# The units' product and copy moved across a block boundary, and SiLU's table loaded earlier

## The chip, the cores and the metric

The program runs on the eight cores of one Trainium2 chip, each core on one batch element. Each core has five engines that run their own instruction streams and meet by semaphores: PE (TensorE, matrix products), ACT (ScalarE, functions and copies), DVE (VectorE), POOL (GpSimd) and SP (SyncE, which here issues the DMAs). The time of a run is that of its slowest core, in microseconds (us) on the device.

## The reference, cut to what matters

Three layers follow each other, each with a residual and a layer norm: a gated linear attention, a cross attention to a context, and a feed-forward with three-valued weights. The change lies at the start of the last:

```python
x = _layernorm(x + attn(x, ...))
x = _layernorm(x + cross_attn(x, ctx_512, ...))
# feed-forward
xq = activation_quant(rms_norm(x))   # s = 127 / max|x| by row; clip(round(s*x)) / s
g = silu(xq @ sign(W_g).T)           # 512 -> 2048
u = xq @ sign(W_u).T
x = _layernorm(x + (g * u) @ sign(W_d).T)
```

The kernel keeps the rounded numbers as whole numbers, and multiplies by the row's unit (1/s, with the norm's root in it) afterwards. That unit belongs to a token. In the products of the third layer the tokens lie along the free dimension, so the unit of each token has to stand in every partition: a tile of 128 x 256 in which all rows are alike, `unit_rows`. It is made by a product of a matrix of ones with a diagonal that holds the units.

## The kernel before

Each core holds its 256 tokens in two tiles of 128 (NT = 2), and 512 features in four (DC = 4). The program has three blocks, one for each layer. Within a block each engine has its own list of instructions; layers 1 and 2 take theirs from tables that set the order by hand, and the tail of layer 2 and all of layer 3 are written out in order. Between blocks every engine drains and meets the others at a barrier (line 1380 is the end of layer 2's block); no engine starts the next block before all have arrived.

The tail of layer 2, after the last output product:

- DVE measures the rows, ACT subtracts the mean, DVE finds the largest value of each row, scales and rounds (lines 1673 to 1689).
- PE meanwhile runs 22 products without a use, `keep_warm` (line 190).
- ACT takes the rounded tiles to 16 bits, `xq` (line 1609), PE transposes them (line 1531), and DVE and ACT each copy one half of the result to `xqT` (lines 1696 and 1611).
- DVE puts the units on a diagonal, `qr` (line 1693), PE multiplies it by the ones (line 1536), and ACT copies the result to `unit_rows` (line 1613), the last instruction of the block on ACT.

Layer 3 works on eight pairs of hidden tiles. For each pair PE makes gate and up products (`up`, line 1765), DVE multiplies the gate by `unit_rows` to `ga` (line 1796), ACT applies SiLU (line 1826), DVE multiplies by the up product to `pf` (line 1801), ACT rounds it to `ph` (line 1830), POOL makes the rest `pl` (line 1839), and PE multiplies both by the down weights (`down`, line 1776). On PE the down product of a pair stands behind the up stage two pairs later (LAG = 2). ACT also turns the down weights of each pair from 8 bits to 32 (line 1824), ahead of the pair's SiLU. ACT evaluates functions from a table that has to be loaded; the compiler places the load ahead of the first ACTIVATE that needs another table. Copies need none of their own.

Of the kernel before, what the change touches and what calls it, by code (L numbers as in the profile page):

```python
# [7 lines left out]
ACT = mybir.ActivationFunctionType  # L8
# [5 lines left out]
P = 128  # L14
CORES = 8
T, D = 256, 512
ROWS = T
NT = ROWS // P
# [284 lines left out]
def layer1(e, a):  # L303
    nc = e.nc
    ctx = ExitStack()
    with ctx:
        sb = lambda name, shape, dt=F32: e.sb(name, shape, dt, ctx)
        S = e.sem
# [38 lines left out]
        tf, yl = sb("tf", [P, 2, HG, P], F16), sb("yl", [P, 2, HG, P], F16)  # L347
# [4 lines left out]
        w0, w, st = sb("w0", [P, HG, P]), sb("w", [P, HG, P]), sb("st", [P, HG, P])  # L352
# [9 lines left out]
        norm = RowNorm(e, 0, 1e-5, ctx)  # L362

        l_xT, l_32, l_16, l_x, l_ctx = (S(n) for n in "l_xT l_32 l_16 l_x l_ctx".split())
        p_ba, d_pre, a_pre, p_G = S("p_ba"), S("d_pre"), S("a_pre"), S("p_G")
        d_x, a_ss = S("d_x"), S("a_ss")

# [13 lines left out]
        d_r, d_w, d_tk, d_tq, d_o, d_onT, d_rope, p_kr, a_kr, p_kv,  a_kv = (  # L381
            S(n) for n in "d_r d_w d_tk d_tq d_o d_onT d_rope p_kr a_kr p_kv a_kv".split())
        d_wl, l_wba = S("d_wl"), S("l_wba")
        d_mask, a_ssk, d_busy, d_bg = S("d_mask"), S("a_ssk"), S("d_busy"), S("d_bg")
        g_bg, g_qsq, g_db, g_mi, g_mask, g_kd, d_r16, g_r1, g_on = (
            S(n) for n in "g_bg g_qsq g_db g_mi g_mask g_kd d_r16 g_r1 g_on".split())

# [35 lines left out]

        def low_made(eng, n):

            eng.wait_ge(*((g_wl, n) if n else (d_wl, 1)))

        def tile_split(eng, n):

# [7 lines left out]
        with nc.Block() as block:  # L437
# [63 lines left out]
            def _(pe):  # L501
# [7 lines left out]
                def gate_(n):  # L509

                    if n == 0:
                        pe.wait_ge(d_busy, 1)
                        stay_busy(10)
                        pe.wait_ge(l_xT, 16)
                        pe.wait_ge(l_wba, 16)
                        for t in range(NT):
                            for k in range(DC):
                                ins = pe.matmul(B[0][:, t * 32:(t + 1) * 32], xT[:, k, t * P:(t + 1) * P], wba[:, k, :],
                                                start=(k == 0), stop=(k == DC - 1))
                        ins.then_inc(p_ba, 1)  # L520
                        stay_busy(0)
                    if n == 3:
                        pe.wait_ge(d_pre, 9)
                        pe.wait_ge(l_32, 16)
                        pe.matmul(B[1][:, 0:NT * HV], upto, gate, start=True, stop=True).then_inc(p_G, 1)
                        pe.matmul(B[2][:, 0:NT * HV], after, gate, start=True, stop=True).then_inc(p_G, 1)
                    if n == 4:
                        pe.wait_ge(l_16, 16)
                        pe.wait_ge(a_pre, 6)
# [480 lines left out]
            def _(dve):  # L1010
# [188 lines left out]
                        dve.tensor_tensor(turned_to(xl, t, half), turned(t, half), turned_to(xh, t, half).bitcast(F32),  # L1199
                                          ALU.subtract).then_inc(e.x_low, 1)  # L1200

                dve.memset(yl[:, 0], 1.0).then_inc(d_busy, 1)
                dve.wait_ge(a_xh, 1)
                dve.tensor_tensor(xl, xT, xh.bitcast(F32), ALU.subtract).then_inc(d_xl, 1)
                dve.wait_ge(a_wh, 1)
# [100 lines left out]
def layer2(e, a):  # L1306
    nc, S, B = e.nc, e.sem, e.bank
    ctx = ExitStack()
    with ctx:
# [26 lines left out]
        xq = sb("xq", [P, NT, D], F16)  # L1336
        lT, ll = two("lT", [P, 2, T], F32R), two("ll", [P, 2, T], F32R)

        l_c = S("l_c")
        l_wq2, l_wr2, l_wo2 = (e.weights_in[n:n + 2] for n in range(0, 6, 2))  # L1340
        l_wk2 = e.weights_in[6]
        BEFORE = e.loaded_before
# [2 lines left out]
        q_A, a_A, d_A, q_B, d_B, g_rope, q_C, a_C, q_D, d_mx, a_D, d_rs, d_D, q_E, a_E, q_F, a_F, d_F, q_G = (  # L1345
            S("m_" + n) for n in "q_A a_A d_A q_B d_B g_rope q_C a_C q_D d_mx a_D d_rs d_D q_E a_E q_F a_F d_F q_G".split())
        a_sg = S("f_a_sg")
        d_mm, a_y, d_q, a_xq, p_xt, g_root, d_unit, p_unit = (
            S("f_" + n) for n in "d_mm a_y d_q a_xq p_xt g_root d_unit p_unit".split())
        SCALED, WHOLE = NT + 2, 2 * NT + 2  # L1350
        ROOTS = 5
        MAGIC = 12582912.0
        l_st = e.weights_in[7:10]
# [26 lines left out]
        with nc.Block() as block:  # L1380
# [41 lines left out]
            def _(pe):  # L1422
# [105 lines left out]
                for t in range(NT):  # L1528
                    pe.wait_ge(a_xq, t + 1)
                    for k in range(DC):  # L1530
                        ins = pe.transpose(bB[k // 2].bitcast(F16)[:, (k % 2 * NT + t) * P:(k % 2 * NT + t + 1) * P],
                                           xq[:, t, k * P:(k + 1) * P], e.ident16)
                        if t == NT - 1 and k % 2:
                            ins.then_inc(p_xt, 1)
                pe.wait_ge(d_unit, 2)
                pe.matmul(bC[:, 0:T], e.ones, qr, start=True, stop=True).then_inc(p_unit, 1)

            @block.scalar
            def _(act):
# [67 lines left out]
                for t in range(NT):  # L1607
                    act.wait_ge(d_q, WHOLE + t + 1)
                    act.activation(xq[:, t, :], centred[:, t, :], ACT.Copy, bias=-MAGIC).then_inc(a_xq, 1)
                act.wait_ge(p_xt, 2)  # L1610
                act.activation(e.xqT[:, 2:4, :].rearrange("p k t -> p (k t)"), bB[1].bitcast(F16)[:, 0:2 * T], ACT.Copy)
                act.wait_ge(p_unit, 1)
                act.activation(e.unit_rows, bC[:, 0:T], ACT.Copy)

            @block.vector
            def _(dve):
# [6 lines left out]
                def rope(u, j):  # L1623
                    n = 3 * u + j
                    dve.wait_ge(q_B, n + 1)
                    if u >= 1:
                        dve.wait_ge(q_C, u)

                    src = bB[n % 2].rearrange("p (h t) -> p h t", h=2)
                    over = lambda table, rows: table[rows, j, :].unsqueeze(1).broadcast_to([rows.stop - rows.start, 2, T])  # L1630
                    whole, low, high = slice(0, P), slice(0, HR), slice(HR, P)
                    if n == 0:
                        dve.wait_ge(l_c, 32)
                    dve.tensor_tensor(rot[:, j], src, over(cosq, whole), ALU.mult).then_inc(d_B, 1)  # L1634
                    for rows, partners in ((whole, whole),) if j < 2 else ((low, high), (high, low)):
                        dve.tensor_tensor(rot2[partners, (1, 0, 2)[j]], src[rows], over(sinq, rows), ALU.mult).then_inc(d_B, 1)  # L1636
# [49 lines left out]
                for t in range(NT):  # L1686
# [3 lines left out]
                dve.wait_ge(g_root, ROOTS)  # L1690
                dve.tensor_tensor(e.unit, amax, roots, ALU.mult).then_inc(d_unit, 1)
                dve.wait_ge(d_unit, 1)
                dve.tensor_tensor(qr.rearrange("p (t n) -> p t n", t=NT), e.ident.unsqueeze(1).broadcast_to([P, NT, P]),
                                  e.unit.unsqueeze(2).broadcast_to([P, NT, P]), ALU.mult).then_inc(d_unit, 1)
                dve.wait_ge(p_xt, 1)
                dve.tensor_copy(e.xqT[:, 0:2, :].rearrange("p k t -> p (k t)"), bB[0].bitcast(F16)[:, 0:2 * T])
# [40 lines left out]
def layer3(e, a, out):  # L1737
    nc, S, B = e.nc, e.sem, e.bank
    ctx = ExitStack()
    with ctx:  # L1740
# [8 lines left out]
        pl = [sb(f"pl{i}", [P, 2, T], F32R) for i in range(2)]  # L1749
        yt = sb("yt", [P, NT, D])  # L1750
        norm = RowNorm(e, 2, 1e-5, ctx)
        h_g, h_u, d_ga, a_ga, d_pf, a_ph, g_pl, d_pl, h_y, d_y = (
            S("h_" + n) for n in "h_g h_u d_ga a_ga d_pf a_ph g_pl d_pl h_y d_y".split())
        LAG = 2
        pairs = lambda x: x.rearrange("p (f t) -> p f t", f=2)
        with nc.Block() as block:  # L1756
            @block.tensor
            def _(pe):
                def up(n):
                    for w, bank, s, used in ((wg, B[n % 2], h_g, d_ga), (wu, B[2 + n % 2], h_u, d_pf)):  # L1760
                        if n >= 2:
                            pe.wait_ge(used, n - 1)
                        for f in range(2):
                            for k in range(DC):
                                ins = pe.matmul(bank[:, f * T:(f + 1) * T], w[:, k, (2 * n + f) * P:(2 * n + f + 1) * P],  # L1765
                                                xqT[:, k, :], start=(k == 0), stop=(k == DC - 1))
                        ins.then_inc(s, 1)

                def down(n):
                    pe.wait_ge(g_pl, n + 1)  # L1770
                    if n == NP - 1:
                        pe.wait_ge(d_pl, 1)
                    for c in range(NT):
                        for f in range(2):
                            for part in (ph, pl):
                                ins = pe.matmul(B[4 + c], part[n % 2][:, f, c * P:(c + 1) * P], wd[:, 2 * n + f, :],  # L1776
                                                start=(n == 0 and f == 0 and part is ph),
                                                stop=(n == NP - 1 and f == 1 and part is pl))
                        if c == NT - 1 or n == NP - 1:
                            ins.then_inc(h_y, 1)  # L1780

                for n in range(NP + LAG):
                    if n < NP:
                        up(n)
                    if n >= LAG:
                        down(n - LAG)

            @block.vector
            def _(dve):
                units = e.unit_rows.unsqueeze(1).broadcast_to([P, 2, T])  # L1790
                for n in range(NP):
                    i2 = n % 2
                    dve.wait_ge(h_g, n + 1)
                    if n >= 2:
                        dve.wait_ge(d_pf, n - 1)
                    dve.tensor_tensor(ga[i2], pairs(B[i2]), units, ALU.mult).then_inc(d_ga, 1)
                    dve.wait_ge(h_u, n + 1)
                    dve.wait_ge(a_ga, n + 1)
                    if n >= 2:
                        dve.wait_ge(g_pl, n - 1)  # L1800
                    dve.tensor_tensor(pf[i2], ga[i2], pairs(B[2 + i2]), ALU.mult).then_inc(d_pf, 1)  # L1801
                    if n in (1, 2):

                        t = n - 1
                        e.input_norm.apply(dve, B[6 + t], xacc[:, t, :], t)
# [14 lines left out]
            @block.scalar  # L1820
            def _(act):
                for n in range(NP):

                    act.activation(wd[:, 2 * n:2 * n + 2, :], e.wd[:, 2 * n:2 * n + 2, :], ACT.Copy)  # L1824
                    act.wait_ge(d_ga, n + 1)
                    act.activation(ga[n % 2], ga[n % 2], ACT.Silu).then_inc(a_ga, 1)  # L1826
                    act.wait_ge(d_pf, n + 1)
                    if n >= 2:
                        act.wait_ge(h_y, n - 1)
                    act.activation(ph[n % 2], pf[n % 2], ACT.Copy).then_inc(a_ph, 1)  # L1830
# [66 lines left out]
```

## Time and profile before

| | us |
|---|---|
| three runs | 397.99, 399.88, 400.44 (median 399.88) |
| profiled execution, time | 399.11 |
| profiled execution, span of core 5 | 397.3 |
| spans of the cores | 393.7 to 397.3 |
| PE busy in the span | 369.1 |
| ACT busy in the span | 233.6 |

The span runs from the first to the last instruction of a core; the time of the execution is a little longer. Times inside the trace count from the span's start. A releaser in square brackets is what ended an engine's idle time; PEq is the sequencer of PE, which stands for the barrier here. In rows that gather several instructions (x8) the duration is that from the first start to the last end.

### The profile page before, as it was taken

How to read it: one execution, taken by the hardware profiler on the slowest of the kernel's cores; microseconds unless marked ns; L12 is line 12 of the kernel's file. 1: busy time of each engine (PE TensorE's matmuls, PEld its weight loads, DVE VectorE, ACT ScalarE, POOL GpSimd, SP SyncE). 2: the span in 40 equal slices, each digit the busy share in tenths (PEclk: the TensorE clock that was granted, in tenths of full speed). 3: DMA queues.
4: the chain of work that ended last, by engine and by line, in shares of the span. 5: the costliest groups of instructions: out<-in, count | busy, mean ns of one | idle time of the engine just before them, and what ended most of it. 6: DMA issues, size and time to landing. Idle time of an engine off the chain costs nothing. (4 is left out here: it accounts for less than half of the span.)

```text
span 397.3 us, 7805 instructions; the slowest of 8 cores (393.7 to 397.3 us)
## 1 busy us (share of the span) xinstructions
PE 369.1 (93%) x3017; PEld 294.5 (74%) x3017; DVE 239.3 (60%) x477; ACT 233.6 (59%) x496; POOL 249.1 (63%) x215
## 2 busy tenths in 40 slices
PE   6799888999999999999999988799999999998993
PEld 3788777899679977896569547678887887656881
DVE  1566895298775778555542355657855668454534
ACT  2669357844758435765335422768767757657750
POOL 0277789768897989769414712787956957231432
PEclk9589999999999999999999999899999999999998
DMA  7999040720033000042009709995999396500001
GB/s 156 323 302 277 25 158 2 200 107 2 0 102 114 2 2 2 0 135 81 0 2 270 233 4 217 332 241 162 148 267 268 86 250 138 157 13 1 2 0 53
DMA packets 11701, 48.04 MB, mean 121 GB/s; under 512 B 1296, under 2 KB 1808, under 8 KB 9872
## 3 DMA queue, kind: packets, MB, share of 16 engines
q1 hardware_dynamic: 11664, 47.54, 42.7%
q8 instruction: 24, 0.39, 0.4%
q14 instruction: 13, 0.11, 0.1%
HBM read 47.01 MB, written 0.52 MB: 120 GB/s over the span
## 5 line engine op out<-in xcount | busy, mean ns | idle before, releaser
L1221 POOL TENSOR_TENSOR w_low<-wp,w_high 128x512 fp32r<-128x512 f32 x31 | 40.1, 1309 | 23.8 <-ACT w_high L892 23.6
L574 PE MATMUL bank<-xh,w_high 128*128 128x256 f32 x192 | 43.5, 323 | 4.3 <-ACT w_high L892 3.4
L1721 POOL TENSOR_TENSOR rot<-rot 128x1024 f32<-128x1024 f32 (+1 forms) x16 | 29.3, 1840 | 28.5 <-DVE rot L1636 28.5
L574 PE MATMUL bank<-xl,w_high 128*128 128x256 f32 x192 | 37.1, 289 | 0.0
L574 PE MATMUL bank<-xh,w_low 128*128 128x256 f32 x192 | 37.0, 289 | 0.0
L574 PEld LDWEIGHTS bank<-xh,w_high 128*128 128x128 f32 x192 | 29.9, 200 | 5.8 <-issue 3.9
L817 PE MATMUL bank<-wo,at 128*128 128x512 f32 x64 | 33.9, 622 | 0.0
L1221 POOL TENSOR_TENSOR w_low<-wz,w_high 128x512 fp32r<-128x512 f32 x16 | 20.4, 1279 | 18.7 <-ACT w_high L892 18.7
L574 PEld LDWEIGHTS bank<-xl,w_high 128*128 128x128 f32 x192 | 29.9, 198 | 0.0
L574 PEld LDWEIGHTS bank<-xh,w_low 128*128 128x128 f32 x192 | 29.8, 198 | 0.0
L1634 DVE TENSOR_TENSOR rot<-bank,cosq 128x512 f32<-128x512 f32 x24 | 16.5, 686 | 17.3 <-PE bank L1459 15.7
L1070 DVE SCALAR_TENSOR_TENSOR yv<-bank,pack,yv 128x255 f32<-128x255 f32 (+2 forms) x48 | 22.7, 477 | 3.1 <-ACT yv L901 2.6
L670 PEld LDWEIGHTS bank<-tc,mneg 128*128 128x128 f16 x448 | 16.2, 96 | 11.2 <-DVE tc L1106 6.0
L1106 DVE TENSOR_TENSOR tc<-bank,pack 128x128 f16<-128x128 f32 x56 | 16.1, 288 | 13.7 <-PE bank L670 13.3
L892 ACT ACTIVATE w_high<-wp 128x512 fp32r<-128x512 f32 x32 | 19.1, 622 | 7.4 <-DMA wp<-in_W_qkv 5.1
L1839 POOL TENSOR_TENSOR pl<-pf,ph 128x512 fp32r<-128x512 f32 (+1 forms) x8 | 9.9, 1238 | 20.9 <-ACT ph L1830 20.9
L1636 DVE TENSOR_TENSOR rot<-bank,sinq 128x512 f32<-128x512 f32 (+1 forms) x32 | 21.9, 685 | 0.5
L670 PE MATMUL bank<-tc,mneg 128*128 128x16 f16 x448 | 19.9, 170 | 2.2 <-DVE tc L1106 2.1
L901 ACT ACTIVATE yv<-bank,pack 128x256 f32<-128x256 f32 x16 | 7.6, 474 | 23.9 <-PE bank L574 23.9
L1584 ACT ACTIVATE bank<-bank,mx 128x256 f32<-128x256 f32 x32 | 14.3, 446 | 8.6 <-DVE mx L1643 8.6
L1439 PE MATMUL bank<-xh,w_high 128*128 128x256 f32 x64 | 18.1, 283 | 1.1 <-PEq L437 1.1
L1257 POOL TENSOR_TENSOR mneg<-m,pack 128x512 f16<-128x512 f32 x16 | 18.3, 1161 | 0.0
(292 smaller groups left out, 1106.2 us busy)
## 6 DMA issues: line engine op xcount, KB each, us to landing
wp<-in_W_qkv SPq DMA_DIRECT2D x8, 512.0 KB, 12.6
wp<-in_W_qkv SPq DMA_DIRECT2D x4, 1024.0 KB, 13.3
wz<-in_W_z SPq DMA_DIRECT2D x4, 1024.0 KB, 8.6
wo<-in_W_out SPq DMA_DIRECT2D x4, 1024.0 KB, 8.6
wkq<-in_w_kc_q SPq DMA_DIRECT2D x4, 768.0 KB, 11.7
wkv<-in_WgT SPq DMA_DIRECT2D x6, 512.0 KB, 9.8
wp<-in_WqT SPq DMA_DIRECT2D x6, 512.0 KB, 9.6
wkv<-in_WuT SPq DMA_DIRECT2D x5, 512.0 KB, 8.5
```

The lines of the kernel that those rows point to most:

```text
L574: ins = pe.matmul(bank, w[:, k, :], x[:, k, :], start=(k == 0 and part == 0), stop=(k == DC - 1 and part == 2))
L670: ins = pe.matmul(FC[:, u * BLK:(u + 1) * BLK], mneg[0][:, u // HG, u % HG, :], unit16[:, u, :] if n == 0 else tc[:, u, :], start=not last ...
L817: ins = pe.matmul((Y, Z)[c], onT[q][:, c, h, :], wo[:, h, :], start=(h == 0), stop=(h == HG - 1))
L892: act.activation(wh[n % RING], raw_tile(n), ACT.Copy).then_inc(a_wh, 1)
L1070: dve.scalar_tensor_tensor(y[:, back:T], B[6 + c % 2][:, 0:T - back], cw[:, f, c, 3 - back:4 - back], y[:, back:T], ALU.mult, ALU.add).the ...
L1106: dve.tensor_tensor(tc, FC[:, 0:2 * HG * BLK].rearrange("p (h t) -> p h t", t=BLK), unit16, ALU.add).then_inc(d_j, 1)
L1221: pool.tensor_tensor(wl[n % RING], raw_tile(n), wh[n % RING].bitcast(F32), ALU.subtract).then_inc(g_wl, 1)
L1257: pool.tensor_tensor(mneg[l][:, c], m[:, c], every(masks16[:, l, :]), ALU.mult).then_inc(g_mask, 1)
L1439: ins = pe.matmul(bA[:, h * T:(h + 1) * T], w[:, h, k, :], x[:, k, :], start=(k == 0 and s == 0), stop=(k == DC - 1 and s == 2))
L1634: dve.tensor_tensor(rot[:, j], src, over(cosq, whole), ALU.mult).then_inc(d_B, 1)
L1636: dve.tensor_tensor(rot2[partners, (1, 0, 2)[j]], src[rows], over(sinq, rows), ALU.mult).then_inc(d_B, 1)
L1721: pool.tensor_tensor(rot[:, tiles], rot[:, tiles], rot2[:, tiles], ALU.add).then_inc(g_rope, 1)
```

## The change

Five edits, of which two move work:

- The product with the ones leaves the end of layer 2 and stands in layer 3 between the first four and the next four gate products of the first pair; ACT's copy to `unit_rows` stands behind the first copy of down weights, and DVE's first product waits for it with a semaphore of its own. The product goes to bank 5.
- ACT gets an ACTIVATE with SiLU on a tile of 128 x 4 whose result nobody reads, between its two roundings to `xq` and its copy to `xqT`.
- The diagonal is written to the first quarter of `ctx_rows` instead of `qr`.
- The tables of the rotation count on the semaphore `l_ctx` of five older loads (80 + 32) instead of one of their own.
- The flag of the first memset counts on `d_wl` instead of a semaphore of its own.

```diff
-        l_c = S("l_c")
+        l_c, TABLES = e.l_ctx, 80 + 32
...
-                pe.wait_ge(d_unit, 2)
-                pe.matmul(bC[:, 0:T], e.ones, qr, start=True, stop=True).then_inc(p_unit, 1)
...
+                act.activation(sm, mx, ACT.Silu)
                 act.wait_ge(p_xt, 2)
                 act.activation(e.xqT[:, 2:4, :].rearrange("p k t -> p (k t)"), bB[1].bitcast(F16)[:, 0:2 * T], ACT.Copy)
-                act.wait_ge(p_unit, 1)
-                act.activation(e.unit_rows, bC[:, 0:T], ACT.Copy)
...
-                        dve.wait_ge(l_c, 32)
+                        dve.wait_ge(l_c, TABLES)
...
-                dve.tensor_tensor(qr.rearrange("p (t n) -> p t n", t=NT), e.ident.unsqueeze(1).broadcast_to([P, NT, P]),
+                dve.tensor_tensor(e.unit_diagonal, e.ident.unsqueeze(1).broadcast_to([P, NT, P]),
                                   e.unit.unsqueeze(2).broadcast_to([P, NT, P]), ALU.mult).then_inc(d_unit, 1)
...
                             for k in range(DC):
                                 ins = pe.matmul(bank[:, f * T:(f + 1) * T], w[:, k, (2 * n + f) * P:(2 * n + f + 1) * P],
                                                 xqT[:, k, :], start=(k == 0), stop=(k == DC - 1))
+                            if n == 0 and f == 0 and w is wg:
+
+                                pe.wait_ge(e.units_ready, 2)
+                                pe.matmul(B[5][:, 0:T], e.ones, e.unit_diagonal, start=True, stop=True).then_inc(h_unit, 1)
                         ins.then_inc(s, 1)
...
+                    if n == 0:
+                        dve.wait_ge(a_unit, 1)
                     dve.wait_ge(h_g, n + 1)
...
                     act.activation(wd[:, 2 * n:2 * n + 2, :], e.wd[:, 2 * n:2 * n + 2, :], ACT.Copy)
+                    if n == 0:
+                        act.wait_ge(h_unit, 1)
+                        act.activation(e.unit_rows, B[5][:, 0:T], ACT.Copy).then_inc(a_unit, 1)
                     act.wait_ge(d_ga, n + 1)
                     act.activation(ga[n % 2], ga[n % 2], ACT.Silu).then_inc(a_ga, 1)
```

ACT at the joint of layers 2 and 3, before. `wd<-wd` is the copy of the down weights, `ga<-ga` is SiLU, and the two branches are the end of one block and the start of the next:

```order
L1609 ACTIVATE xq<-rot 128x512 [waits f_d_q] x2
L1611 ACTIVATE xqT<-bank 128x512 [waits f_p_xt]
L1613 ACTIVATE unit_rows<-bank 128x256 [waits f_p_unit]
L1380 UNCONDITIONAL_BRANCH
L1820 UNCONDITIONAL_BRANCH [waits barrier_Pool_Activation_PE_DVE_SP_release]
L1824 ACTIVATE wd<-wd 128x1024
L1826 ACT_TABLE_LOAD
L1826 ACTIVATE ga<-ga 128x512 [waits h_d_ga]
```

The same stretch of ACT in the changed kernel, where `sm<-mx` is the added SiLU:

```order
L1609 ACTIVATE xq<-rot 128x512 [waits f_d_q] x2
L1610 ACT_TABLE_LOAD
L1610 ACTIVATE sm<-mx 128x4
L1612 ACTIVATE xqT<-bank 128x512 [waits f_p_xt]
L1382 UNCONDITIONAL_BRANCH
L1826 UNCONDITIONAL_BRANCH [waits barrier_Pool_Activation_PE_DVE_SP_release]
L1830 ACTIVATE wd<-wd 128x1024
L1833 ACTIVATE unit_rows<-bank 128x256 [waits h_h_unit]
L1835 ACTIVATE ga<-ga 128x512 [waits h_d_ga]
```

The load has moved ahead of the transposed copy and of the barrier, and the copy to `unit_rows` behind both.

PE at the same joint, before. `bank<-pack,xq` are the transposes, `bank<-qr,ones` is the product with the ones:

```order
L1531 MATMUL bank<-pack,xq 128x128 [waits f_a_xq]
L1531 MATMUL bank<-pack,xq 128x128 x3
L1536 MATMUL bank<-qr,ones 128x256 [waits f_d_unit]
L1380 UNCONDITIONAL_BRANCH
L1757 UNCONDITIONAL_BRANCH [waits barrier_Pool_Activation_PE_DVE_SP_release]
L1765 MATMUL bank<-xqT,wg 128x256 x8
L1765 MATMUL bank<-xqT,wu 128x256 x8
```

And PE in the changed kernel:

```order
L1533 MATMUL bank<-pack,xq 128x128 [waits f_a_xq]
L1533 MATMUL bank<-pack,xq 128x128 x3
L1382 UNCONDITIONAL_BRANCH
L1757 UNCONDITIONAL_BRANCH [waits barrier_Pool_Activation_PE_DVE_SP_release]
L1765 MATMUL bank<-xqT,wg 128x256 x4
L1770 MATMUL bank<-ctx_rows,ones 128x256 [waits f_d_unit]
L1765 MATMUL bank<-xqT,wg 128x256 x4
L1765 MATMUL bank<-xqT,wu 128x256 x8
```

PE's last work in layer 2 is now the transposes, and the product with the ones stands inside the first group of gate products.

## Rows read from the trace of the kernel before

**Rows 1.** The page's first part: busy us, share of the span, instructions.

```profile
PE 369.1 (93%) x3017; PEld 294.5 (74%) x3017; DVE 239.3 (60%) x477; ACT 233.6 (59%) x496; POOL 249.1 (63%) x215
```

**Rows 2.** Cores: us from first to last instruction, mean granted clock.

```profile
core 3: 393.7 us, clock 0.988
core 4: 396.6 us, clock 0.980
core 5: 397.3 us, clock 0.976
```

**Rows 3.** Chain of waits, core 5: start us, us, engine, tile written, line.

```profile
361.83 1.28 ACT L1826
...
363.12 0.64 ACT ga L1826
...
366.60 2.11 PE bank L1776 x8
```

**Rows 4.** Windows, core 5: us, PE, PEld, DVE, ACT, POOL busy, PEclk, DMA share, GB/s.

```profile
366.60:389.72 23.12, 23.09 (x141) 18.51 (x142) 10.60 (x16) 13.48 (x20) 8.64 (x7) 1.00 0.00 1
251.70:255.12 3.42, 3.42 (x16) 2.54 (x14) 1.29 (x2) 3.04 (x3) 3.16 (x2) 0.50 0.99 334
```

**Rows 5.** Line 1380, the block's end: duration ns min/median/max, first and last start.

```profile
L1380 PEldq DRAIN  x1: 923/923/923, 359.2 to 359.2; - x1
...
L1380 ACTq DRAIN  x1: 401/401/401, 360.1 to 360.1; - x1
```

**Rows 6.** Timeline of ACT: start us, us, engine, line, op, out<-in, [idle before <-releaser].

```profile
357.98 1.15 ACT L1609 ACTIVATE xq<-rot 128x512 f16<-128x512 f32 x2 [2.41 <-DVE rot L1689]
359.62 0.60 ACT L1611 ACTIVATE xqT<-bank 128x512 f16<-128x512 f16 x1 [0.49 <-PE bank L1531]
360.12 0.38 ACT L1613 ACTIVATE unit_rows<-bank 128x256 f32<-128x256 f32 x1
360.77 1.06 ACT L1824 ACTIVATE wd<-wd 128x1024 fp32r<-128x1024 fp8e4 x1 [0.27 <-PEq L1380]
```

**Rows 7.** Timeline of PE at the joint, the same columns.

```profile
358.67 0.92 PE L1531 MATMUL bank<-pack,xq 128*128 128x128 f16 x8 [0.19 <-ACT xq L1609]
359.42 0.65 PE L1536 MATMUL bank<-qr,ones 128*128 128x256 f32 x2
360.79 1.03 PE L1765 MATMUL bank<-xqT,wg 128*128 128x256 f16 x8 [0.71 <-PEq L1380]
...
365.15 1.04 PE L1765 MATMUL bank<-xqT,wu 128*128 128x256 f16 x8
```

**Rows 8.** Timeline of ACT in layer 1: around a table load, and a small ACTIVATE.

```profile
17.03 0.20 ACT L868 ACTIVATE kdec<-bank 128x32 f32<-128x32 f32 x1
...
119.16 0.39 ACT L896 ACTIVATE xT<-bank 128x256 f32<-128x256 f32 x1
119.57 1.28 ACT L924 ACT_TABLE_LOAD   x1
120.86 0.60 ACT L924 ACTIVATE dec<-bank 128x512 f32<-128x512 f32 x1
```

**Rows 9.** Timeline of DVE, the first product of layer 3.

```profile
361.86 0.69 DVE L1796 TENSOR_TENSOR ga<-bank,unit_rows 128x512 f32<-128x512 f32 x1 [1.92 <-PE bank L1765]
```

**Rows 10.** Timeline of PE in layer 2: the hole, and work at either clock.

```profile
251.16 0.65 PE L1473 MATMUL bank<-rot,wqr 128*64 128x256 f32 x4 [2.01 <-POOL rot L1721]
...
253.32 2.00 PE L1483 MATMUL bank<-wp,qr 64*128 64x256 f32 x8
...
331.86 1.89 PE L1501 MATMUL bank<-pT,wp 128*128 128x256 f32 x8
333.68 1.14 PE L1483 MATMUL bank<-wp,qr 64*128 64x256 f32 x8
```

**Rows 11.** Windows of core 3 at the same place, columns as in rows 4.

```profile
246.00:248.96 2.96, 0.49 (x6) 0.04 (x2) 2.20 (x4) 1.59 (x3) 1.31 (x2) 1.00 1.04 378
248.96:252.40 3.44, 3.44 (x27) 2.50 (x27) 1.84 (x4) 2.72 (x3) 3.19 (x2) 1.00 0.99 326
```

More of the change, by code:

```diff
@@ L364, in layer1 @@
         l_xT, l_32, l_16, l_x, l_ctx = (S(n) for n in "l_xT l_32 l_16 l_x l_ctx".split())
+        e.l_ctx = l_ctx
         p_ba, d_pre, a_pre, p_G = S("p_ba"), S("d_pre"), S("a_pre"), S("p_G")
@@ L383, in layer1 @@
         d_wl, l_wba = S("d_wl"), S("l_wba")
-        d_mask, a_ssk, d_busy, d_bg = S("d_mask"), S("a_ssk"), S("d_busy"), S("d_bg")
+        d_mask, a_ssk, d_bg = S("d_mask"), S("a_ssk"), S("d_bg")
         g_bg, g_qsq, g_db, g_mi, g_mask, g_kd, d_r16, g_r1, g_on = (
@@ L424, in low_made @@
         def low_made(eng, n):
-            eng.wait_ge(*((g_wl, n) if n else (d_wl, 1)))
+            eng.wait_ge(*((g_wl, n) if n else (d_wl, 2)))
         def tile_split(eng, n):
@@ L511, in gate_ @@
                     if n == 0:
-                        pe.wait_ge(d_busy, 1)
+                        pe.wait_ge(d_wl, 1)
                         stay_busy(10)
@@ L1200, in xturn @@
                                           ALU.subtract).then_inc(e.x_low, 1)
-                dve.memset(yl[:, 0], 1.0).then_inc(d_busy, 1)
+                dve.memset(yl[:, 0], 1.0).then_inc(d_wl, 1)
                 dve.wait_ge(a_xh, 1)
@@ L1347, in layer2 @@
         a_sg = S("f_a_sg")
-        d_mm, a_y, d_q, a_xq, p_xt, g_root, d_unit, p_unit = (
-            S("f_" + n) for n in "d_mm a_y d_q a_xq p_xt g_root d_unit p_unit".split())
+        d_mm, a_y, d_q, a_xq, p_xt, g_root, d_unit = (
+            S("f_" + n) for n in "d_mm a_y d_q a_xq p_xt g_root d_unit".split())
         SCALED, WHOLE = NT + 2, 2 * NT + 2
+        e.units_ready, e.unit_diagonal = d_unit, e.ctx_rows[:, 0]
         ROOTS = 5
@@ L1751, in layer3 @@
         norm = RowNorm(e, 2, 1e-5, ctx)
-        h_g, h_u, d_ga, a_ga, d_pf, a_ph, g_pl, d_pl, h_y, d_y = (
-            S("h_" + n) for n in "h_g h_u d_ga a_ga d_pf a_ph g_pl d_pl h_y d_y".split())
+        h_g, h_u, d_ga, a_ga, d_pf, a_ph, g_pl, d_pl, h_y, d_y, h_unit = (
+            S("h_" + n) for n in "h_g h_u d_ga a_ga d_pf a_ph g_pl d_pl h_y d_y h_unit".split())
+        a_unit = S("h_a_unit")
         LAG = 2
```

## The prediction

> **What bounds the kernel now.** I read the page's engine shares first: PE is busy for 93% of the span [rows 1], so a microsecond in which PE stands still is usually a microsecond lost. The list of cores comes next [rows 2]: core 5, the profiled one, is the slowest at 397.3 us, and the fastest is at 393.7. Five cores stand at 396.6 or more (core 4 the lowest of them, core 5 the highest), the other three well below. The reader should keep this gap in mind, since its cause returns below.
>
> The change touches the joint between layer 2 and layer 3, so the chain of waits is read from there [rows 3]. At the joint every engine runs out of work and meets the others at the block's end. Then the chain goes through ACT, not PE: a copy of the down weights, the table load for SiLU (1.28 us), SiLU itself, DVE's product, ACT's rounding, POOL's difference, and only at 366.60 PE's first down product. From there to 389.72 PE is busy for 23.09 of 23.12 us [rows 4]. So what the joint costs is read off one number: when the first down product starts. Whatever moves it moves the end by as much.
>
> What held the joint? ACT's drain begins at 360.1 and lasts 0.40, PE's begins at 359.2 and lasts 0.92 [rows 5]: ACT is the last to arrive, at 360.50, when its copy of the unit rows ends (360.12 + 0.38 [rows 6]). PE restarts at 360.79 [rows 7], 0.29 after ACT is through.
>
> **The change, part by part.**
>
> *Out of layer 2.* The product with the ones (0.65 us from its start to the end of its second half [rows 7]) and ACT's copy of the unit rows (0.38) leave. If nothing came in, ACT would be done with its transposed copy at 359.62 + 0.60 = 360.22 [rows 6], and the joint would open 0.28 us earlier.
>
> *The table load comes in.* ACT's two roundings end at 357.98 + 1.15 = 359.13 and the transposed copy starts at 359.62 [rows 6]: a gap of 0.49 us. A load takes 1.28 us [rows 3, 8], it starts when the instruction ahead has ended (119.16 + 0.39 = 119.55, load at 119.57), and the instruction behind starts when it has ended (120.85, then 120.86). So the load runs from 359.15 to 360.43. The small SiLU that calls for it (128x4) has no row. The nearest is a 128x32 ACTIVATE of 0.20 us [rows 8], the upper bound; the lower is 0.10, because an ACTIVATE overlaps the next by about 0.10 (the transposed copy's row ends at 360.22, the copy behind it starts at 360.12). I take 0.15, between two near ends. The transposed copy then starts at about 360.60 instead of 359.62, ends at 361.20, and PE restarts 0.29 later at **361.49 instead of 360.79: 0.70 us late**. The load does not fit into the gap; its 0.8 us of excess outweigh the 0.28 that was cleared.
>
> The Trainium skill, on the page "ScalarE: Activation LUTs", section "What ACT_TABLE_LOAD costs", speaks still more against this place: it counts a drain of about 1380 ns on top of the load, 2.66 us for a switch. No row here shows that drain: the ACTIVATE behind the load starts 0.01 us after it. By the page the joint would open some 2.1 us late; it is a rival below.
>
> *In layer 3's block*, counted from PE's restart. Before, DVE's first product began 1.07 after it (361.86 [rows 7, 9]) once the eight gate matmuls had ended. Now the product with the ones stands between the fourth and the fifth. Its price: eight float32 passes of this size take 331.86 to 333.68 [rows 10], 0.23 each, so its two passes take 0.46; the upper bound is the 0.65 of [rows 7]. The eight gate matmuls are then done at 1.53. The new wait of DVE is for ACT's copy of the unit rows: ACT first makes the down weights (1.06 us [rows 6]), by which time the product with the ones has ended too (half of 0.87, plus 0.46 to 0.65), so that copy runs from about 1.09 to 1.47, just ahead of 1.53. DVE's product therefore starts 0.46 later than it did, and its 0.69 us end at 2.22. SiLU, which the load held until 2.33 (363.12 [rows 3]), now starts at about 2.25. Of the 1.28 us load only 0.08 comes back here: most of it ran beside DVE's product, and the ones take the rest. All behind SiLU (product, rounding, difference) keeps its length, so the first down product comes 5.73 after the restart instead of 5.81. PE itself would be free for it: its last matmuls of the up stage ended at 5.40 (366.19 [rows 7]), 0.46 more makes 5.86 to the modelled end, and consecutive groups overlap by 0.17 (1.04 long, 0.87 apart).
>
> *The other edits* cost nothing: the rotation tables count on the semaphore of five older loads, which landed a layer earlier; the flag that starts the first matmuls is the same memset; the diagonal is written at the same place in DVE's order into another tile. No DMA and no POOL instruction moves. What the table load was hidden by is DVE's product; SiLU is late next by that product and the ones ahead of it.
>
> Sum so far: 0.70 − 0.08 = **0.6 us slower**.
>
> *PE's clock.* This is the term without a row of its own. PE's last transposes end at 358.67 + 0.92 = 359.59 [rows 7]. Before, the product with the ones filled PE until 360.07, and 0.72 us of hole followed. Now the hole reaches from 359.59 to 361.49: **1.90 us**. The nearest holes of this trace are at 249 us. On core 5 a hole of 2.01 us ended at 251.16 [rows 10]; over 251.70 to 255.12 the granted clock is then 0.50 [rows 4], the 1.2 GHz level, with PE busy all the time. On core 3 a hole of 2.47 us (PE busy for 0.49 of 2.96) is followed by a clock of 1.00 [rows 11]. Seven cores have a hole of two microseconds or more at this place; on five the clock fell, and those five are the ones at 396.6 us or more [rows 2]. So a hole of this size goes either way, by core, and a core on which it falls is the one that sets the time. The price: eight passes that take 1.14 us at the full clock [rows 10] took 2.00 in that stretch, a factor of 1.75, so 3.42 us at half clock lose 3.42 × (1 − 1/1.75) = 1.47 us of PE's work. Bounds: 1.71 if PE is exactly half as fast, 0.9 if part of the slow stretch falls before the restart or under a wait. Nothing hides it: the up stage and the down products behind it are PE's, and PE waits for nobody afterwards. I take the fall, at 1.47, because the hole is nearest in length to the one of core 5 and eight cores each get a chance. Sum: 0.6 + 1.5 = **2.1 us slower**.
>
> **The rivals.**
>
> *The clock holds on the cores that matter.* For: core 3, and the holes of 0.7 us at this joint today. Against: five of seven. Then only the 0.6 remain: 399.7 on the profiled execution's time.
>
> *The load hides, and it gets faster.* If the load could run beside the roundings ahead of it, the transposed copy would keep its 359.62, the joint would open 0.28 earlier at 360.51, the hole would be 0.9 and the block would win its 0.08: 399.11 − 0.36 = 398.75. The point that decides is the start of the transposed copy: before 359.90 the change wins at the joint, after it loses. Against: each load of this trace stands between two instructions with no overlap.
>
> *ACT stands still behind the load.* If ACT paused after a load for as long again as the load takes (1.28 us [rows 8]), the transposed copy would start 1.3 us later than I say, the hole would grow to 3.2 us and the clock surely fall: 399.11 + 0.6 + 1.3 + 1.5 = 402.5. Against: the 0.01 us between a load's end and the next ACTIVATE [rows 8]. The page of the Trainium skill named above states such a pause, of 1380 ns.
>
> **How the numbers follow.** The profiled execution took 399.11 us with a span of 397.3. The median of the three runs is 399.88, and the mean of all four is 399.36. On the profiled one the forecast is 401.2; on the mean of four, 401.4, which I give. Chances: clock falls 0.64; clock holds 0.25; load hides 0.07; pause behind the load 0.04. Runs of before reach from 397.99 to 400.44, about 1.2 to each side. The first case with its bounds and this scatter holds 399.9 to 402.9; the second is centred at 400.0. A range of **399.2 to 402.9** leaves out most of the third and fourth and a part of the second, two in ten.
>
> One per cent is 4 us, about what a measurement can tell from no change. No case reaches that by itself: faster than 395.9 only by scatter on the third (0.02), slower than 403.9 by the fourth or by the first on a slow start (0.06), within 0.92.
>
> **What would show it.** ACT's load should start within 0.03 of the end of its second rounding and its transposed copy about 1.0 us later relative to the transposes; PE's hole at the joint should be near 1.9 us; SiLU should start some 2.25 after PE's restart, with no load ahead of it; the first down product some 5.7 after the restart at full clock, about 7.2 where the clock falls; and on the slowest core a granted clock of 0.50 for some 3.4 us shortly after the restart. A copy that starts before 359.9 on this scale, or a slowest core that keeps 1.00, would prove the forecast wrong.

## The result, and the profile after

The changed kernel takes 401.38 us (median of 16 runs), the kernel before 399.59 (16 runs of its own): a ratio of 1.0040, with a 95% interval of 1.0028 to 1.0053. It is slower by some 1.6 us (1.1 to 2.1 by the interval), well below one per cent, and the direction is clear. Three of the 16 runs of the changed kernel had one die held at a lower clock throughout: the medians here count such runs, the ratios leave them out, the median of the other 13 is 401.26, and the profiled execution, at 401.72 us with core 4 slowest at 399.9, is the highest of them.

Three of the eight cores first, with span and mean granted clock:

```profile
core 1: 395.0 us, clock 0.983
...
core 4: 399.9 us, clock 0.974
...
core 7: 394.2 us, clock 0.987
```

Cores 1 and 7 stand where the fast cores of before stood [rows 2]; the other six are at 398.4 to 399.9, above the highest core of before's profile. Only a part of what parts the two groups arises at the joint. Cores 1 and 7 restart there at 358.48 and 357.70, the other six between 360.43 and 361.99, so core 4 is 3.51 us behind core 1 before any product of layer 3 runs, and 4.9 at the end. The six are also the cores whose clock had fallen around 249 us, at the place of the hole of [rows 10] (core 4: 0.50 over 252.90 to 256.30; core 1: 1.00 over 250.22 to 253.63). What the joint adds is read from its own rows. ACT of core 4 there (start us, us, engine, line, operation, out<-in, [idle before <-releaser]), which answers [rows 6]:

```profile
358.55 1.15 ACT L1609 ACTIVATE xq<-rot 128x512 f16<-128x512 f32 x2 [2.41 <-DVE rot L1688]
359.71 1.28 ACT L1610 ACT_TABLE_LOAD   x1
361.01 0.20 ACT L1610 ACTIVATE sm<-mx 128x4 f32<-128x4 f32 x1
361.12 0.58 ACT L1612 ACTIVATE xqT<-bank 128x512 f16<-128x512 f16 x1
361.97 1.06 ACT L1830 ACTIVATE wd<-wd 128x1024 fp32r<-128x1024 fp8e4 x1 [0.27 <-PEq L1382]
```

The load starts 0.01 us after the second rounding ends (359.70), and the transposed copy starts when load and small SiLU are through. And PE of the same core, which answers [rows 7]:

```profile
359.23 0.92 PE L1533 MATMUL bank<-pack,xq 128*128 128x128 f16 x8 [0.20 <-ACT xq L1609]
361.99 0.94 PE L1765 MATMUL bank<-xqT,wg 128*128 128x256 f16 x4 [1.84 <-PEq L1382]
362.73 1.06 PE L1770 MATMUL bank<-ctx_rows,ones 128*128 128x256 f32 x2
363.58 1.06 PE L1765 MATMUL bank<-xqT,wg 128*128 128x256 f16 x4
364.43 1.57 PE L1765 MATMUL bank<-xqT,wu 128*128 128x256 f16 x8
...
369.25 0.48 PE L1780 MATMUL bank<-wd,ph 128*128 128x512 f32 x1
```

The transposes end at 360.15, and the copy that waits for them starts at 361.12: 0.97 us behind, where before it was 0.03. PE stands for 1.84 us. Then its products are slow: the four gate products behind the ones took 0.85 from their start to the next group's. The windows of core 4 (us, then busy us of PE, PEld, DVE, ACT, POOL, PEclk, DMA share, GB/s) say why:

```profile
362.10:365.51 3.41, 3.41 (x16) 2.36 (x15) 0.69 (x1) 1.35 (x3) 0.00 (x0) 0.50 0.01 2
...
369.25:392.36 23.11, 23.08 (x144) 18.50 (x142) 10.44 (x16) 13.40 (x19) 8.66 (x7) 1.00 0.00 1
```

A granted clock of 0.50 (1.2 GHz) for 3.41 us behind the hole, and then, as before [rows 4], 23.1 us of PE without a gap. Core 1 has the same hole, and its clock held:

```profile
358.48 0.60 PE L1765 MATMUL bank<-xqT,wg 128*128 128x256 f16 x4 [1.85 <-PEq L1382]
358.92 0.60 PE L1770 MATMUL bank<-ctx_rows,ones 128*128 128x256 f32 x2
359.35 0.60 PE L1765 MATMUL bank<-xqT,wg 128*128 128x256 f16 x4
...
364.27 0.50 PE L1780 MATMUL bank<-wd,ph 128*128 128x512 f32 x1
```

From the restart to the first down product it takes 364.27 − 358.48 = 5.79 us, on core 4 it takes 369.25 − 361.99 = 7.26. The clock fell on six cores (7.04 to 7.26) and held on two (5.79 each). The chain of waits of core 4 has moved with it:

```profile
361.99 0.94 PE bank L1765 x4
362.93 0.85 PE bank L1770 x2
363.79 5.71 PE bank L1765 x44
369.50 1.84 PE bank L1780 x8
```

Before, the chain left the joint through ACT, DVE and POOL [rows 3]. Now it is PE from the restart on: at half clock PE is later than everything it used to wait for.

### The profile page after: what moved, and what is told of

Read it like the earlier page. It is cut to its first block and busy times, and to the rows that moved or that the text cites. A ratio compares the mean times of both kernels' runs of the same rounds, so it can differ in the third digit from the quotient of the medians.

```text
span 399.9 us, 7807 instructions; the slowest of 8 cores (394.2 to 399.9 us)
## 1 busy us (share of the span) xinstructions
PE 372.1 (93%) x3017; PEld 297.2 (74%) x3017; DVE 239.4 (60%) x477; ACT 233.5 (58%) x497; POOL 249.3 (62%) x215
```

## Experiments

The theory: the load does not fit into ACT's gap and opens the joint 0.64 us late, and the hole that this makes lets the clock fall on cores that set the time. The rival: what costs is the other half of the change, the product with the ones inside the gate products and DVE's new wait behind it. The three small edits (the diagonal's tile and the two semaphores) stand in the first three runs as they do in the change; one of these runs is faster than the kernel before, so these edits do not explain the loss. In the first four runs the kernel before took 399.84 us (35 runs), in the second four 399.43 (29 runs).

### The hole filled

```diff
 # behind PE's last transposes, in the changed kernel
+                keep_warm(e, pe, bA[:, 0:e.warm.shape[1]], 6)
```

> The changed kernel with six products without a use (128x512, f16, some 0.22 us each) on PE behind its last transposes, so that PE works on through 1.3 of the 1.84 us of the hole at the joint; all else as changed. Theory (the load's excess opens the joint 0.64 us late, and the hole then costs some 1.45 us by a half clock on the cores that set the time): the hole shrinks to about 0.5 us, the granted clock stays 1.00 for the 7 us behind the restart on all eight cores, the first down product comes 5.8 us after the restart on each of them instead of 7.0 to 7.3 on six, and the time is about 399.9 to 400.2, some 1.4 below the changed kernel and some 0.5 above the kernel before. Rival (the product with the ones inside the gate products, and DVE's new wait behind it, are the cost; the clock is beside the point): the first down product stays at 7 us or more after the restart and the time at 401.4.

Measured: 400.26 us, ratio 1.0016 (1.0004 to 1.0028). PE of its slowest core, core 3, and a window from the restart to the first down product:

```profile
359.59 1.46 PE L190 MATMUL bank<-pack 128*128 128x512 f16 x6
361.60 0.60 PE L1766 MATMUL bank<-xqT,wg 128*128 128x256 f16 x4 [0.55 <-PEq L1382]
...
367.39 0.50 PE L1781 MATMUL bank<-wd,ph 128*128 128x512 f32 x1
```

```profile
361.60:367.39 5.79, 5.79 (x51) 4.89 (x51) 1.98 (x3) 4.09 (x6) 1.27 (x1) 1.00 0.00 1
```

The hole is 0.55 us, the clock stays at 1.00, and on all eight cores the first down product comes 5.78 to 5.79 after the restart. Nothing else of the change was touched: by the ratios 1.0 us (1.0040 to 1.0016) went with the low clock, and 0.6 us are left (0.2 to 1.1), the size of the late joint. The time lies just above the 399.9 to 400.2 that were expected. The rival falls: product and wait stand where the change put them.

### The load back in layer 3

```diff
-                act.activation(sm, mx, ACT.Silu)
```

> The changed kernel without the added SiLU: the table load goes back to its place ahead of the first SiLU of layer 3; the product with the ones and its copy stay in layer 3. Theory: the joint opens some 0.28 us earlier than in the kernel before (ACT's last copy ends 0.6 us after the transposes), the hole of PE is about 0.9 us and no core shows a lower clock behind it. In layer 3 the load stands behind the copy of the unit rows, so SiLU starts about 2.75 us after the restart instead of 2.33, and the first down product about 6.2 instead of 5.81. Sum 0.1 to 0.2 us over the kernel before: 399.7. Rival (product and wait in layer 3 are the cost): it stays near 401.4, or above, since SiLU is later still.

Measured: 399.82 us, ratio 0.9994 (0.9983 to 1.0006). ACT of core 0, then PE of core 0:

```profile
362.11 0.38 ACT L1832 ACTIVATE unit_rows<-bank 128x256 f32<-128x256 f32 x1
362.51 1.28 ACT L1834 ACT_TABLE_LOAD   x1
363.80 0.63 ACT L1834 ACTIVATE ga<-ga 128x512 f32<-128x512 f32 x1
```

```profile
361.04 0.60 PE L1764 MATMUL bank<-xqT,wg 128*128 128x256 f16 x4 [0.93 <-PEq L1382]
...
367.29 0.50 PE L1779 MATMUL bank<-wd,ph 128*128 128x512 f32 x1 [0.41 <-POOL pl L1847]
```

SiLU starts 2.76 us after the restart (363.80 − 361.04), the first down product 6.25 after it, 0.44 later than before; the joint opens about 0.28 earlier. The two cancel within what can be measured. Half of the change, by itself, is neutral.

### The load in the earlier gap

```diff
                 for t in range(NT):
                     act.wait_ge(d_mm, t + 1)
                     ...
+                act.activation(sm, mx, ACT.Silu)
                 for t in range(NT):
                     act.wait_ge(d_q, WHOLE + t + 1)
                     act.activation(xq[:, t, :], centred[:, t, :], ACT.Copy, bias=-MAGIC).then_inc(a_xq, 1)
-                act.activation(sm, mx, ACT.Silu)
```

> The changed kernel with the added SiLU one loop earlier on ACT: ahead of its two roundings, where it is idle for 2.41 us waiting for DVE, instead of behind them; all else as changed. Theory: the load (1.28) and the small SiLU (0.2) fit into that wait, the roundings start where they did, the transposed copy starts 0.03 us after the transposes again, PE's hole is about 0.9 us, no core shows a lower clock behind the restart, and the first down product comes 5.8 us after it. The joint opens 0.28 us earlier than in the kernel before: about 399.2 to 399.3. Rival (product and wait in layer 3 are the cost): 401.4, as the changed kernel.

Measured: 399.19 us, ratio 0.9985 (0.9971 to 0.9998). ACT of core 5:

```profile
354.87 0.69 ACT L1606 ACTIVATE rot<-bank,minus_mean 128x512 f32<-128x512 f32 x1 [0.67 <-DVE minus_mean L1672]
355.58 1.28 ACT L1607 ACT_TABLE_LOAD   x1
356.87 0.21 ACT L1607 ACTIVATE sm<-mx 128x4 f32<-128x4 f32 x1
357.97 1.15 ACT L1610 ACTIVATE xq<-rot 128x512 f16<-128x512 f32 x2 [0.89 <-DVE rot L1688]
359.61 0.60 ACT L1612 ACTIVATE xqT<-bank 128x512 f16<-128x512 f16 x1 [0.49 <-PE bank L1533]
```

One line further up, the load lies in a wait for DVE and still leaves 0.89 us of it. On every core PE's hole is 0.93, no clock falls there, and the first down product comes 5.78 to 5.79 after the restart. The same change is now faster than the kernel before, though its interval only just leaves out no difference, and by the ratios 2.2 us under the change as made.

### The load alone, in the kernel before

```diff
 # before.py: product and copy stay in layer 2
+                act.activation(sm, mx, ACT.Silu)
                 act.wait_ge(p_xt, 2)
```

> The kernel before with only the added SiLU at the place of the change, between the roundings and the transposed copy; the product with the ones and its copy stay in layer 2. Theory: the transposed copy starts about 0.95 us late and the copy of the unit rows behind it too, so PE restarts 0.95 us later; PE worked until the product with the ones, so its hole is about 1.65 us. That lies between the 1.5 after which the clock was seen to hold and the 1.84 after which it fell on six of eight cores, so on some cores it falls. SiLU starts about 1.8 us after the restart and the first down product at about 5.3 where the clock holds, 6.8 where it falls: +0.4 us on held cores, +1.9 on others; time 400 to 401.5. Rival (product and wait in layer 3 are the cost, the load at its new place is a gain): 0.5 us below the kernel before, 399.1.

Measured: 400.96 us, ratio 1.0019 (1.0001 to 1.0037). PE of core 1, where the clock fell, and of core 0, where it held:

```profile
361.10 1.79 PE L1766 MATMUL bank<-xqT,wg 128*128 128x256 f16 x8 [1.63 <-PEq L1380]
...
367.92 0.48 PE L1777 MATMUL bank<-wd,ph 128*128 128x512 f32 x1
```

```profile
359.19 1.03 PE L1766 MATMUL bank<-xqT,wg 128*128 128x256 f16 x8 [1.63 <-PEq L1380]
...
364.48 0.50 PE L1777 MATMUL bank<-wd,ph 128*128 128x512 f32 x1
```

The same hole of 1.63 us on both; 6.82 us to the first down product on the one, 5.29 on the other. It fell on two cores of eight (cores 1 and 2). Without the load in layer 3 the first down product comes 0.52 earlier after the restart than before, but the hole, and with it the joint, is 0.91 longer than the 0.72 of before. So the load at this place seems to lose without the moved product, too; the interval only just leaves out no difference.

### The load alone, in the earlier gap

```diff
 # before.py: product and copy stay in layer 2
+                act.activation(sm, mx, ACT.Silu)
                 for t in range(NT):
                     act.wait_ge(d_q, WHOLE + t + 1)
```

> The kernel before with only the added SiLU, at the place where the load was seen to be covered: ahead of ACT's two roundings, in its wait of 2.41 us. The product with the ones and its copy stay in layer 2. Theory: nothing at the joint moves (PE's hole stays 0.72, no lower clock behind it), SiLU starts right after DVE's first product, 0.53 us earlier, and the first down product comes 5.28 us after the restart, as in the run with the load alone: 0.5 us below the kernel before, 399.3. Rival (the early SiLU delays the roundings, or the freed 0.53 us is taken back by PE, which has its up stage to finish): no difference to the kernel before, 399.8.

Measured: 399.31 us, ratio 0.9983 (0.9967 to 0.9999). PE of core 0:

```profile
360.76 1.03 PE L1766 MATMUL bank<-xqT,wg 128*128 128x256 f16 x8 [0.71 <-PEq L1380]
...
366.03 0.50 PE L1777 MATMUL bank<-wd,ph 128*128 128x512 f32 x1
```

The joint is untouched and the first down product comes 5.27 after the restart, 0.54 earlier than in [rows 3]. Of a load of 1.28 us only this much was ever on the path.

### The copy alone moved

```diff
 # beside the early SiLU: layer 2
-                pe.matmul(bC[:, 0:T], e.ones, qr, start=True, stop=True).then_inc(p_unit, 1)
+                pe.matmul(bD[1][:, 0:T], e.ones, qr, start=True, stop=True)
...
-                act.wait_ge(p_unit, 1)
-                act.activation(e.unit_rows, bC[:, 0:T], ACT.Copy)
 # layer 3: ACT's first instruction; DVE's first product waits for a_unit
+                act.activation(e.unit_rows, B[5][:, 0:T], ACT.Copy).then_inc(a_unit, 1)
                 for n in range(NP):
```

> The run before this one, and besides the copy of the unit rows alone moved: the product with the ones stays at the end of layer 2 but writes the bank of the later down products, and ACT copies it to the unit rows as its first instruction in layer 3, ahead of the first copy of down weights; DVE's first product waits for that copy. Theory: ACT arrives at the joint 0.28 us earlier, with PE the second at nearly the same time; PE's hole is 0.45 us; the copy (0.38) is done well ahead of DVE's first product (1.07 after the restart), SiLU starts as in the run before this one, and the first down product 5.3 us after the restart: 0.8 us below the kernel before, 399.0. Rival (PE's drain takes ACT's place as the last to arrive, or the copy delays the first down weights): 399.3, as the run with the early SiLU alone.

Measured: 398.70 us, ratio 0.9987 (0.9977 to 0.9997). PE of core 5:

```profile
359.90 1.03 PE L1765 MATMUL bank<-xqT,wg 128*128 128x256 f16 x8 [0.44 <-PEq L1380]
...
365.19 0.50 PE L1776 MATMUL bank<-wd,ph 128*128 128x512 f32 x1
```

The hole is 0.44 on each core and the first down product still comes 5.29 after the restart: by the trace 0.28 us better than the run with the early SiLU alone. By time the two can't be told apart, their intervals overlap.

### The hole at 249 us filled

```diff
 # beside all of the run before this one: layer 2, stage C of PE's list
                 for j in range(3):
+                    if u == 0 and j == 2:
+                        for _ in range(12):
+                            pe.matmul(bD[0][:, 0:T], e.ident16, e.warm[:, 0:T], start=True, stop=True)
                     pe.wait_ge(g_rope, 2 * u + (1, 1, 2)[j])
```

> The run before this one with twelve products without a use (128x256, f16, 0.11 us each) on PE in layer 2's first pair, ahead of its wait for the third rotated tile, where PE has a hole of up to 2.5 us at 249 us; they write a bank that is not yet in use. Theory (a hole of 1.6 us or more can cost a half clock of 3.4 us, on whichever core it falls, and the slowest core is one of them): the hole shrinks to about 1.1 us, no core shows 0.50 behind it, and the slowest core is 1.1 to 1.4 us faster: 397.6 to 398.0. Rival (work behind that hole waits for its weights anyway, and PE makes up for a slow stretch there): the clock stays 1.00 but the time stays at 399.0.

Measured: 397.91 us, ratio 0.9962 (0.9949 to 0.9975). PE of core 4, and a window behind the hole:

```profile
249.64 1.48 PE L1473 MATMUL bank<-pack 128*128 128x256 f16 x12
252.18 0.65 PE L1476 MATMUL bank<-rot,wqr 128*64 128x256 f32 x4 [1.06 <-POOL rot L1723]
```

```profile
252.18:255.60 3.42, 3.42 (x26) 2.48 (x27) 1.82 (x4) 2.70 (x3) 3.16 (x2) 1.00 1.00 374
```

The hole of [rows 10] is down to 1.06, and on none of the eight cores did the clock fall behind it; in the profiled execution of the run before it fell there on two (cores 2 and 4). This kernel beats both others, by the ratios 1.5 us under the kernel before and some 3 under the change, and 1.0 under the run before, whose interval (0.9977 to 0.9997) lies wholly above this one. These are five runs only. On three cores the clock still fell at 235 to 237 us, at the joint of layers 1 and 2, which no run filled.

### Fewer products without a use

```diff
-                keep_warm(e, pe, bA[:, 0:e.warm.shape[1]], 22)
+                keep_warm(e, pe, bA[:, 0:e.warm.shape[1]], 13)
```

> The kernel before with 13 instead of 22 products without a use between the last output product of layer 2 and the transposes; nothing else. No instruction waits for them, and PE waits for ACT's rounding behind them, so by waits alone nothing moves. Theory: PE's hole ahead of the transposes grows from 0.2 to about 2.2 us, the granted clock is 0.50 over 3.4 us behind it on most cores, part of which lies under the joint's own wait; the first down product comes up to 1.4 us later, and the time is 0.5 to 1.4 us above the kernel before, 400.3 to 401.2. Rival (a hole costs by what waits for it, not by the clock): 399.8.

Measured: 401.02 us, ratio 1.0034 (1.0019 to 1.0048). Two windows of core 1, behind a hole of 2.14 us ahead of the transposes:

```profile
358.20:361.60 3.40, 2.68 (x14) 1.54 (x13) 0.42 (x1) 2.06 (x4) 0.00 (x0) 0.50 0.00 0
361.60:365.00 3.40, 3.40 (x18) 2.34 (x16) 1.23 (x2) 2.21 (x3) 0.00 (x0) 0.50 0.01 2
```

The clock fell on all eight cores, on two of them for twice as long. The first down product comes 6.6 to 7.2 us after the restart instead of 5.81. Nothing waits for the nine products that were taken out, and without them the kernel is about as slow as the change.

### All holes ahead of layer 3, side by side

| PE's longest hole there, us | runs | cores on which the clock fell |
|---|---|---|
| 0.44 to 0.72 | before; hole filled; early load alone; copy alone moved; hole at 249 us filled | 0 of 40 |
| 0.93 | load back; load in the earlier gap | 0 of 16 |
| 1.63 | load alone | 2 of 8 |
| 1.84 | the change | 6 of 8 |
| 2.13 | fewer products | 8 of 8 |

Each kernel stands here with one profiled execution, and with this place alone. At 249 us, in the nine kernels that leave the hole there, a single hole of 2.0 to 2.5 us was followed by a fall on 29 of 56 cores and by none on 27. So the hole's length raises the chance at the joint, but does not decide by itself.

## Why the prediction came out as it did

**The late joint.** Predicted: restart 0.70 us late, hole 1.90. Measured: hole 1.84, so 0.64 late. The load behaved as in layer 1; the small SiLU held the copy back by 0.11 (361.01 to 361.12), where 0.15 was taken.

**The block behind it.** Predicted: SiLU 2.25 after the restart, first down product 5.73. On the cores with the clock at 1.00 it is 2.30 and 5.79. The gain of 0.08 that the sum took off for this was 0.02: the whole saving of the load in layer 3 was eaten by the product with the ones ahead of it. The run with the load alone shows what the saving is without that product, 0.52.

**The clock.** That it would fall on the cores that set the time was the step on which the forecast stood, and it did, on six of eight; the first down product came at about 7.2 on those, as said. On a core the price was 1.25 to 1.47 us (7.04 to 7.26 against 5.79), near the 1.47 taken.

**The sum.** Here a term was mis-sized. The sum gave 2.1 us; the ratio gives 1.6 (1.1 to 2.1), the medians 1.8. The late joint and the block behind it come to the 0.62 that was summed, so the term is the clock's. Filling the hole took 1.0 us off the ratio (1.0040 to 1.0016), not the 1.47 that was added as if the fall struck every run's slowest core at full price. Two things on record speak against that "as if". In the run with the load alone, core 1 fell, paid 1.53 us (6.82 against 5.29) and ended last at 398.6; core 4, which held at the joint, ended at 397.5, so that fall can have cost the execution 1.1 at most. And the profiled execution of the change is not a typical one: its eight cores have a mean granted clock of 0.9745, while over the 13 runs that the ratio counts it is 0.9787, against 0.9809 for the kernel before in the runs beside the experiments. A stretch of 3.41 us at 0.50 takes 0.0043 from a core's mean (3.41 × 0.5 / 397), so by an estimate the change added about half such a stretch to a core (0.0022 of 0.0043), where its trace shows six of them at the joint on eight cores; in which stretch, these means do not say. Each of the two ratios has an interval of about 0.5 us to either side, so how much of the difference is chance stays open; the clock of the cores at the joint is known only for the profiled executions. That the absolute forecast of 401.4 lies so close to 401.38 is luck: it was put on a mean of 399.36, 0.2 below the later median of 399.59, and its step of 2.1 was 0.3 above that of the medians.

**The rivals.** The clock held on two cores, and those are the two fastest, though mostly for what happened ahead of the joint; that it holds on all took an experiment. The load did not hide at its new place, and the experiment that moved it one loop up won what the rival had priced: 0.6 us below the kernel before by its ratio (0.1 to 1.2), against 0.36. No pause shows behind the load: the next ACTIVATE starts 0.02 us after its end, in the earlier gap 0.01. The drain that the Trainium skill's page "ScalarE: Activation LUTs" adds to a load ("What ACT_TABLE_LOAD costs") is not to be seen in these runs.

## What to carry to other kernels

A gap on an engine covers a moved instruction only if it is as long as the instruction: 0.49 us stood here for a load of 1.28, while a gap of 2.41 lay one loop earlier. Before a joint of all engines, ask who arrives last and how long PE will stand; a hole of PE that grows towards two microseconds can cost a second time, by the clock behind it, more than the wait that made it: here 1.25 to 1.47 us on a core, for a joint that was 0.64 late. Products without a use in such a hole cost nothing that shows here (six at the joint, twelve at 249 us); both times they ended before the others arrived.

## What had not been expected

How the falls grow with the hole at the joint: none of 56 cores up to 0.93 us, two of eight at 1.63, six at 1.84, all at 2.13; and yet at 249 us holes as long or longer held the clock on about half of the cores. The core that has the fall and the one that has not show the same program, and in the change the same hole; what decides between them is not shown. That nine of the products of `keep_warm`, for which nobody waits, are worth 1.4 us by themselves (ratio 1.0034 without them). And that a hole the change never touched, the one at 249 us, was worth as much (398.70 to 397.91) as all that the moved load and copy could win at the joint (399.43 to 398.70).
